# One transformer kernel: GpSimd work cut into quarters, projections moved in the slot table, stack and bias loads moved to ScalarE's queue

## Chip, cores and metric

The kernel runs on one core of one Trainium2 chip. The metric is device time in microseconds (us) of that core; smaller is better. Times of several executions are compared by their median.

## What is computed

For each of 16 sequences (batches) of 512 rows and 512 columns, the reference computes a finite-difference step, a conditioned transformer layer, an expert adapter with a layer norm, and a rotation:

```python
x = _L0_cond_ref(...)                      # differences of x, relu
emb = silu(_sin_emb(timestep)) @ W_ada + b_ada; scale, shift = split(emb)
x = _ln(src) * (1.0 + scale) + shift
q, k, v = (x @ W + b for each), 16 heads of 32
scores = q k^T / sqrt(32) + attention_bias; scores = where(src_mask, -inf, scores)
ctx = softmax(scores) @ v
x = x + (ctx @ Wo + bo)
h = _ln(x) * g2 + beta2
y = x + _gelu2(h @ W1 + b1) @ W2 + b2      # 512 -> 2048 -> 512
hidden = gelu(y @ down_W^T + down_b)       # 512 -> 128
hidden = hidden @ expert_W[id]^T + expert_b[id] + domain_emb[id]
z = _ln(hidden @ up_W^T + up_b + y) * ln_gamma + ln_beta
out = rotate pairs of columns of z by (theta, phi)
```

The attention bias is 16 x 16 x 512 x 512 floats and streams from device memory. Large products are computed as three passes over a high and a low part of each operand.

## The kernel before

`layers` first computes what batch 0 needs, then walks a table of time slots, 64 for each batch. A slot is one 128x512 block of attention scores (one head, one tile of 128 queries). Sixteen slots are one group of four heads; a batch has four groups. Every engine runs the same loop over slots `s` of step `n` in its own program order and waits on semaphores; the constants at the top of the file say in which slot each further piece of work stands. Step `n` computes the attention of batch `n`, everything behind attention for batch `a = n - 1`, and the input, Q/K of the first group and V for batch `c = n + 1`. So steps 1 to 14 have the same content; step 0 has no `a`, step 15 has no `c`, and step 16 has `a` alone.

The work of a slot, in order of dependence: TensorE makes a score block three slots ahead (`score_block`, L919 and the mask product L920, one PSUM bank); VectorE adds the bias and takes the row minimum (`score_step`, L1106); ScalarE takes the exponential (`exp`, L738); TensorE transposes it into one PSUM bank (`turn_block`, L928, bank `turned`); ScalarE copies that out (`copy_turned`, L746); and every fourth slot TensorE multiplies four transposed blocks by V (`pv`, L949). Each bank is single, so a score block waits for VectorE's read of the one before, and a transpose for ScalarE's copy of the one before.

Around these stand, by slot: the last context part and the output projection (`o_fill`, slots 3 to 6), its layer norm and transposition (slots 4 to 10, "Z" in the names: `middle`, L1065, L882, L819, L822, L1155), sixteen feed-forward steps (`ff1` in odd slots 11 to 41, `ff2` in even slots 14 to 44), the Q/K projections of groups 1 to 3 (slots 0 and 2, 16 and 18, 30 and 32) and of the next batch's group 0 (45 and 47), the next input's transposition (`input_turn`, slots 36 to 39, through the bank `turned`, with a wait of `turn_block` for VectorE's read, L1083), the adapter (slots 44 to 54), the four V projections (50, 52, 54, 56), layer norm of the result (55), GpSimd's gain, offset and four sine products over the whole 128x2048 tile (behind slot 55, L701 to L710), and VectorE's rotation (62, L1210). `scale_context` (L1125) stands in the second slot of each group and waits for the `pv` of that same slot.

Before a group starts, Q and K parts in `parts` are copied by DMA within SBUF into `stack`, one head at a time (`load_stack`): four transfers of 32 partitions and 128 KB for a head, issued in the slots 9 to 12 of the group before. `score_block` of head `j` waits for them. ScalarE's `q_hi`, which overwrites `parts`, waits for the last of them.

SyncE's queue issues, in this program order within a slot: stack copies, a bias load (256 rows of 2 KB for two blocks, behind the wait that their buffer is transposed), the next input, masks and the store of a result, and weights (`load_split`, 512 KB each, as soon as the six-deep ring has room). GpSimd's other large operations are the bias rows added to whole 128x2048 tiles: L687 (`b2`, slot 8), L695 (`up_b`, slot 44) and L718 (`bo`, slot 40).

Of the kernel before, what the change touches and what calls it, by code (L numbers as in the profile page):

```python
# [16 lines left out]
F32 = mybir.dt.float32  # L17
# [34 lines left out]
QK_AT = ((45, 47), (0, 2), (16, 18), (30, 32))  # L52
CTX_LAST_AT, O_AT, Z_TURN_AT = 1, 3, 8
FF1_AT, FF2_AT = 11, 14
LOAD_X_AT, STATS_AT, ADAPT_AT, EXPERT_AT, X_TURN_AT = 8, 18, 26, 20, 36
# [380 lines left out]
def layers(nc, keep, prepare_with, x1, mask, bias, ada_rows, split_w, expert_T, Wq, bq, Wk, bk, Wv, bv, Wo, bo, W1, b1, W2, b2, g2, beta2,  # L436
# [3 lines left out]
    with ExitStack() as ctx:  # L440
# [43 lines left out]
        o_full, o_read, z_ready, z_turned, z_wide, z_hi, z_lo, res_biased = (  # L484
            sem(n) for n in ("o_full", "o_read", "z_ready", "z_turned", "z_wide", "z_hi", "z_lo", "res_biased"))
# [4 lines left out]
        normed, affine, sined, out_ready = (sem(n) for n in ("normed", "affine", "sined", "out_ready"))  # L490
# [79 lines left out]
        with nc.Block() as block:  # L570

            @block.sync
            def _(sp):
                def load_stack(gg, j):

                    if gg:
                        sp.wait_ge(score_full, 16 * (gg - 1) + 12 + j + 1)
                    sp.wait_ge(qk_hi, 2 * gg + 2)
                    sp.wait_ge(qk_lo, 2 * gg + 2)
                    for quad, (q, step) in enumerate(((0, 2), (1, 1), (0, 3), (1, 2))):  # L580
                        sp.dma_start(stack[DH * quad:DH * (quad + 1), j, :, :].bitcast(F32),  # L581
                                     parts[DH * j:DH * (j + 1), q:q + step + 1:step, :].bitcast(F32)).then_inc(stack_in[j], 16)

# [31 lines left out]
                for j in range(HG):  # L615
                    load_stack(0, j)
# [3 lines left out]
                for n in range(B + 1):  # L620
                    a, c = n - 1, n + 1
                    for s in range(SLOTS):
                        t = SLOTS * n + s
                        i = s % 16
# [14 lines left out]
                        if s == 1 and n >= 2:  # L639
                            sp.wait_ge(out_ready, 2 * (n - 1))  # L640
# [3 lines left out]
                sp.wait_ge(out_ready, 2 * B)  # L644
# [4 lines left out]
            def _(pool):  # L649
# [14 lines left out]

                pool.wait_ge(keep["ident_in"], 16)
# [8 lines left out]
                pool.tensor_tensor(xin[0][:], xin[0][:], bcast(row["bo"]), ALU.add).then_inc(xin_biased, 1)  # L674
                for slot in (-2, -1):
                    split_lo(slot)
                for n in range(B + 1):
                    a, c = n - 1, n + 1
                    for s in range(SLOTS):
                        t = SLOTS * n + s  # L680
                        split_lo(t)
                        if a >= 0:
                            if O_AT <= s < O_AT + TB:
                                root(var_z, rstd_z, TB * a + s - O_AT + 1, s - O_AT)
                            if s == Z_TURN_AT:
                                pool.wait_ge(z_ready, a + 1)
                                pool.tensor_tensor(res[:], res[:], bcast(row["b2"]), ALU.add).then_inc(res_biased, 1)  # L687
# [5 lines left out]
                            if s == Y_AT:  # L693
                                pool.wait_ge(y_read, TB * a + TB)
                                pool.tensor_tensor(res[:], tok[:], bcast(row["up_b"]), ALU.add).then_inc(y_biased, 1)  # L695
# [3 lines left out]
                            if s == NORM_AT:  # L699
                                pool.wait_ge(normed, 2 * a + 1)  # L700
# [10 lines left out]
                        if c < B:  # L711
# [4 lines left out]
                            if s == X_TURN_AT + KB:  # L716
                                pool.wait_ge(x_turned, KB * c + KB)
                                pool.tensor_tensor(xin[c % 2][:], xin[c % 2][:], bcast(row["bo"]), ALU.add).then_inc(xin_biased, 1)  # L718
# [614 lines left out]
```

## Time and profile before

| | us |
|---|---|
| median of 3 runs | 4827.24 (4826.14 to 4832.1) |
| profiled execution, its time | 4833.72 |
| its span, first to last instruction | 4831.9 |
| TensorE matmul busy in that span | 4177.3 |
| one step of the slot table (the window from 2283.0 to 2549.6) | 266.6 |

The busy time of an engine is a share of the whole span; what bounds a stage is read from the waits in it. A wait is listed as the engine and line that waited, what released it, and the sum, count and longest of these waits. In the timeline, a line is one instruction or several merged (xN), and the bracket is the idle time of its engine just ahead of it and what ended that.

### The profile page before, as it was taken

What the parts mean: (1) busy time and instruction counts of PE and PEld (TensorE: products, weight loads), DVE (VectorE), ACT (ScalarE), POOL (GpSimd) and SP (SyncE); (2) the same over time, 40 slices, a digit from 0 to 9 for tenths busy, and PEclk for the clock granted to TensorE, in tenths of its full rate; (3) what the DMA queues carried; (4) which work ended last, traced back from release to release, by engine and by line L of the source; (5) the groups of instructions that cost most, each with busy time, mean ns of one, the idle gap of its engine ahead of it and who ended that gap; (6) DMA issues with size and microseconds to landing.
All of it is one profiled execution on the core that took longest, in us unless ns stands there. A gap on an engine that the chain in (4) does not pass through costs nothing.

```text
span 4831.9 us, 70103 instructions
## 1 busy us (share of the span) xinstructions
PE 4177.3 (86%) x25329; PEld 3062.8 (63%) x25720; DVE 2653.0 (55%) x5144; ACT 2039.9 (42%) x4344; POOL 798.3 (17%) x477
## 2 busy tenths in 40 slices
PE   6994679898888989898988989898989989898977
PEld 3442457676666757676766767676767667676755
DVE  8993445555545555555555555555555555555453
ACT  0001455445444454444444444544454444445441
POOL 0002022302002020302021121202020210203021
PEclk9997899999999999999999999999999999998998
DMA  3325667676766666676757666666757576666643
GB/s 121 106 97 153 191 205 242 192 227 185 214 178 207 214 185 202 188 229 178 228 175 212 198 206 209 200 193 173 234 180 226 179 208 203 203 212 177 206 127 100
DMA packets 398996, 914.01 MB, mean 189 GB/s; under 512 B 46000, under 2 KB 67296, under 8 KB 398656
## 3 DMA queue, kind: packets, MB, share of 16 engines
q1 hardware_dynamic: 389696, 891.67, 60.9%
q10 hardware_dynamic: 8448, 16.78, 0.9%
q8 instruction: 210, 3.44, 0.3%
q0 software_dynamic: 512, 1.05, 0.1%
q14 instruction: 130, 1.06, 0.1%
HBM read 715.94 MB, written 58.79 MB: 160 GB/s over the span
## 4 chain that ended last, share of the span: by engine, by line
PE 63%; DMA 8%; SPq 6%; DVE 5%; ACT 4%; issue 3%; POOL 1%; another core or an unknown queue 0%; POOLq 0%; ACTq 0%; DVEq 0%
PE bank L861 44%; DMA stack<-parts 8%; PE bank L928 7%; SPq L581 5%; PE bank L919 4%; PE bank L949 4%; ACT probT L746 2%; PE bank L920 2%; PE bank L882 1%; PE bank L1000 1%; PE bank L935 1%; DVE prob L1106 1%; SPq L508 1%; DVE parts L1098 1%; ACT prob L738 1%
## 5 line engine op out<-in xcount | busy, mean ns | idle before, releaser
L746 ACT ACTIVATE probT<-bank 128x512 f32<-128x512 f32 x1024 | 610.1, 596 | 1844.6 <-PE bank L928 1841.9
L1106 DVE CUSTOM_DVE_ANT_0 prob<-bank,prob 128x512 f32<-128x512 f32 x1024 | 704.3, 688 | 869.2 <-remote 391.7
L861 PE MATMUL bank<-zT,w 128*128 128x512 f32 x3072 | 817.5, 416 | 51.6 <-issue 44.9
L861 PE MATMUL bank<-w,gparts 128*128 128x512 f32 x3072 | 781.8, 403 | 55.2 <-DVE gparts L1161 54.7
L928 PE MATMUL bank<-ident,prob 128*128 128x128 f32 x4096 | 642.7, 281 | 138.3 <-ACT probT L746 87.3
L738 ACT ACTIVATE prob<-prob,low 128x512 f32<-128x512 f32 x1024 | 733.0, 716 | 45.8 <-DVE low L1106 45.3
L861 PEld LDWEIGHTS bank<-zT,w 128*128 128x128 f32 x3072 | 591.0, 195 | 190.4 <-issue 59.0
L928 PEld LDWEIGHTS bank<-ident,prob 128*128 128x128 f32 x4096 | 514.4, 145 | 297.5 <-issue 96.6
L919 PE MATMUL bank<-stack 128*128 128x512 f32 x1024 | 514.4, 502 | 214.1 <-DMA stack<-parts 98.5
L861 PEld LDWEIGHTS bank<-w,gparts 128*128 128x128 f32 x3072 | 571.4, 189 | 174.0 <-issue 61.3
L861 PE MATMUL bank<-xT,w 128*128 128x512 f32 x1536 | 419.6, 425 | 10.2 <-DVE xT L1083 8.1
L663 POOL TENSOR_TENSOR rstd<-var,minus_half 128x1 f32<-128x1 f32 x192 | 118.2, 616 | 1737.2 <-DVE var L543 1737.1
L919 PEld LDWEIGHTS bank<-stack 128*128 128x128 f32 x1024 | 199.3, 195 | 307.8 <-issue 172.8
L1167 DVE TENSOR_SCALAR gel<-bank,b_col 128x512 f32<-128x512 f32 x256 | 192.2, 751 | 347.7 <-PE bank L861 340.5
L861 PEld LDWEIGHTS bank<-xT,w 128*128 128x128 f32 x1536 | 311.1, 204 | 82.3 <-issue 9.9
L920 PE MATMUL bank<-mask_add,mask_eye 128*128 128x512 bf16 x633 | 260.9, 412 | 0.0
L829 ACT ACTIVATE gel<-gel 128x512 f32<-128x512 f32 x256 | 160.1, 625 | 177.9 <-DVE gel L1167 177.5
L718 POOL TENSOR_TENSOR xin<-xin,bo_row 128x2048 f32<-128x2048 f32 x15 | 72.6, 4841 | 961.2 <-PE bank L882 961.2
L861 PE MATMUL bank<-w,zT 128*128 128x512 f32 x768 | 200.6, 411 | 18.0 <-DVE zT L1129 18.0
L949 PE MATMUL bank<-probT,V_main 128*32 128x128 f32 x6144 | 210.1, 278 | 0.0
L920 PEld LDWEIGHTS bank<-mask_add,mask_eye 128*128 128x128 bf16 x1024 | 101.4, 99 | 165.4 <-issue 125.8
L861 PE MATMUL bank<-w,xT 128*128 128x512 f32 x768 | 203.0, 414 | 0.0
(175 smaller groups left out, 5021.7 us busy)
## 6 DMA issues: line engine op xcount, KB each, us to landing
w<-split_w SPq DMA_DIRECT2D x720, 512.0 KB, 4.4
prob<-in_fside_Bx16xSxS SPq DMA_DIRECT2D x512, 512.0 KB, 4.2
stack<-parts SPq DMA_DIRECT2D x1024, 128.0 KB, 6.5
split_w<-w SPq DMA_DIRECT2D x48, 512.0 KB, 3.3
field<-in_x SPq DMA_DIRECT2D x16, 1024.0 KB, 5.3
x<-total ACTq DMA_DIRECT2D x16, 1024.0 KB, 5.9
xin<-x SPq DMA_DIRECT2D x16, 1024.0 KB, 10.4
out<-tok SPq DMA_DIRECT2D x16, 1024.0 KB, 7.7
```

The costliest lines, as they stand in the source:

```text
L581: sp.dma_start(stack[DH * quad:DH * (quad + 1), j, :, :].bitcast(F32), parts[DH * j:DH * (j + 1), q:q + step + 1:step, :].bitcast(F32)).th ...
L663: pool.tensor_tensor(rstd[:, q:q + 1], var[:, q:q + 1], minus_half[:, q:q + 1], ALU.pow).then_inc(done, 1)
L738: act.activation(prob[:, m % PROBS, :], prob[:, m % PROBS, :], ACT.Exp, bias=low[:, i:i + 1], scale=-1.0, accum_out=total[:, gg % 2, i:i + ...
L746: act.activation(probT[:, m % TURNED, :], turned[:], ACT.Copy).then_inc(turn_copied, 1)
L829: act.activation(gel[:, 0, :], gel[:, 1, :], ACT.Tanh, scale=1.702).then_inc(f_tanh, 1)
L861: mm = te.matmul(dst, stat(hs, k), mov(hm, k), start=start and n == 0, stop=stop and n == count - 1)
L919: te.matmul(score[:], stack[:, j, 0, q * P:(q + 1) * P], stack[:, j, 1, :], start=True, stop=False)
L920: te.matmul(score[:], mask_eye[:], mask_add[:, q, :], start=False, stop=True).then_inc(score_full, 1)
L928: mm = te.transpose(turned[:, k * P:(k + 1) * P], prob[:, m % PROBS, k * P:(k + 1) * P], ident[:])
L949: mm = te.matmul(context[DH * j:DH * (j + 1), q * P:(q + 1) * P], held, probT[:, (HG * quad + j) % TURNED, k * P:(k + 1) * P], start=k == ...
L1106: v.tensor_tensor_reduce(prob[:, m % PROBS, :], score[:], prob[:, m % PROBS, :], -1.0, MIN_START, ALU.add, ALU.min, low[:, i:i + 1]).then_ ...
L1167: v.tensor_scalar(gel[:, 1, :], proj[:], col["b1"][:, f:f + 1], 0.5, ALU.add, ALU.mult).then_inc(f_wide, 1)
```

## The change

It changes five things.

- GpSimd's additions and products over 128x2048 tiles become four over 128x512 each, in slots of their own (`B2_AT`, `BO_AT`, `UP_B_AT`, and one behind each quarter of `UP_AT`), and VectorE's normalisation and rotation follow by quarters.
- The Q/K projections of group 1 move from slots 0 and 2 to 7 and 9; V projections from 50, 52, 54, 56 to 49, 51, 54, 58; `up` from 51, 51, 53, 53 to 52, 53, 55, 56. `scale_context` moves one slot later, except at the end of a batch.
- The next input is transposed in slots 36, 38, 40 and 42 through the bank `proj`, which Q/K projections and `ff1` use too; `turn_block` no longer waits for it.
- In the Z stage VectorE makes two of the four products with `g2` (`z_raised`) that ScalarE made.
- `load_stack` and the bias loads move from SyncE's program to ScalarE's; the stack of group 1 is loaded from slot 10, not 9. SyncE keeps weights, inputs, masks and stores.

```diff
-QK_AT = ((45, 47), (0, 2), (16, 18), (30, 32))
+QK_AT = ((45, 47), (7, 9), (16, 18), (30, 32))
+STACK_AT = (9, 10, 9, 9)
+X_TURN_AT = (36, 38, 40, 42)
-V_AT, UP_AT = (50, 52, 54, 56), (51, 51, 53, 53)
-V_BANK, UP_BANK = (1, 2, 3, 2), (3, 0, 1, 0)
-NORM_AT, ROTATE_AT = 55, 62
+V_AT, UP_AT = (49, 51, 54, 58), (52, 53, 55, 56)
+V_BANK, UP_BANK = (1, 2, 1, 2), (3, 0, 3, 0)
+BO_AT, B2_AT, UP_B_AT = (43, 44, 50, 51), (13, 15, 17, 19), (45, 46, 47, 48)
+ROTATE_AT = (57, 59, 61, 62)
...
             def _(sp):
-                        if 16 - LEAD - HG <= i < 16 - LEAD and n < B and (t // 16 + 1) < G * B:
-                            load_stack(t // 16 + 1, i - (16 - LEAD - HG))
-                        if s % 2 and t + 7 < BLOCKS:
-                            sp.wait_ge(turn_full, block_entry(t) + 1)
-                            load_bias(sp, (t + 7) // 2)
...
             def _(pool):
-                                pool.tensor_tensor(res[:], res[:], bcast(row["b2"]), ALU.add).then_inc(res_biased, 1)
+                            if s in B2_AT:
+                                q = B2_AT.index(s)
+                                pool.wait_ge(z_ready, TB * a + q + 1)
+                                add_row(res[:, q, :], res[:, q, :], "b2", res_biased)
...
+                            for q in range(TB):
+                                if s == UP_AT[q] + 1:
+                                    pool.wait_ge(normed, TB * a + q + 1)
+                                    pool.tensor_tensor(tok[:, q, :], tok[:, q, :], row["gamma"][:], ALU.mult).then_inc(gained, 1)
...
             def _(act):
+                def load_stack(gg, j):
+                    if gg:
+                        act.wait_ge(score_full, 16 * (gg - 1) + 12 + j + 1)
+                    act.wait_ge(qk_hi, 2 * gg + 2)
+                    act.wait_ge(qk_lo, 2 * gg + 2)
+                    for quad, (q, step) in enumerate(((0, 2), (1, 1), (0, 3), (1, 2))):
+                        act.dma_start(stack[DH * quad:DH * (quad + 1), j, :, :].bitcast(F32),
+                                     parts[DH * j:DH * (j + 1), q:q + step + 1:step, :].bitcast(F32)).then_inc(stack_in[j], 16)
...
                         if t < BLOCKS:
                             copy_turned(t)
+                        if s % 2 and t + 7 < BLOCKS:
+                            load_bias(act, (t + 7) // 2)
...
                             ctx_hi_part(n, s - CTX_AT)
+                        gg = t // 16 + 1
+                        if n < B and gg < G * B and 0 <= s % 16 - STACK_AT[gg % G] < HG:
+                            load_stack(gg, s % 16 - STACK_AT[gg % G])
                         split_hi(t)
...
             def _(te):
-                        te.wait_ge(qk_full, 2 * G * b)
-                    turn(turned if b else sums[k], xin[b % 2], k, x_turned)
+                    if b:
+                        await_proj()
+                        filled["x"] = KB * b + k + 1
+                    turn(proj if b else sums[k], xin[b % 2], k, x_turned)
...
-                            if c < B and X_TURN_AT <= s < X_TURN_AT + KB:
-                                te.wait_ge(x_lo, KB * c + s - X_TURN_AT + 1)
                             turn_block(t)
...
             def _(v):
-                        if s % 16 == 1 and 1 < t <= BLOCKS + 1:
+                        if (s == CTX_LAST_AT or s > 16 and s % 16 == 2) and 1 < t <= BLOCKS + 1:
                             scale_context(t // 16 - 1)
```

## Rows read from the trace of the kernel before

**Rows 1.** Page, top: busy us, share of the span and instructions of each engine.
```profile
PE 4177.3 (86%) x25329; PEld 3062.8 (63%) x25720; DVE 2653.0 (55%) x5144; ACT 2039.9 (42%) x4344; POOL 798.3 (17%) x477
```

**Rows 2.** Waits of TensorE: line, what released it, us in total, times, longest.
```profile
PE bank L919 <- DMA stack<-parts: 98.5, 72, 6.1
PE bank L928 <- ACT probT L746: 87.3, 145, 5.3
PE bank L919 <- DVE low L1106: 86.8, 76, 3.3
PE bank L861 <- DVE gparts L1161: 54.7, 33, 1.8
PE bank L928 <- DVE xT L1083: 46.0, 32, 1.4
PE bank L861 <- issue: 44.9, 45, 6.8
...
PE bank L919 <- issue: 28.8, 14, 4.3
...
PE bank L882 <- ACT probT L746: 12.9, 44, 0.5
```

**Rows 3.** Windows: slots 57 to 63, then one step; busy us, PEclk, DMA share, GB/s.
```profile
2260.50:2283.00 22.50, 13.10 (x107) 8.35 (x108) 14.09 (x21) 11.96 (x27) 18.53 (x8) 0.77 0.99 260
...
2283.00:2549.60 266.60, 236.35 (x1534) 180.08 (x1559) 143.15 (x305) 123.43 (x267) 45.88 (x26) 0.97 0.67 202
```

**Rows 4.** Timeline of slots 36 to 39: start us, us, engine, line.
```profile
2185.59 0.66 PE L928 MATMUL bank<-ident,prob 128*128 128x128 f32 x4 [1.44 <-DVE xT L1083]
```

**Rows 5.** Timeline of slots 33 and 34: VectorE, then TensorE.
```profile
2166.31 0.69 DVE L1125 TENSOR_TENSOR ctxT<-bank,scales 128x512 f32<-128x512 f32 x1 [1.62 <-PE bank L949]
...
2168.34 3.01 PE L861 MATMUL bank<-w,gparts 128*128 128x512 f32 x12 [1.75 <-DVE gparts L1161]
```

**Rows 6.** Timeline of the Z stage, slots 7 to 11.
```profile
2314.97 0.50 PE L919 MATMUL bank<-stack 128*128 128x512 f32 x1 [1.19 <-DVE low L1106]
...
2315.45 4.55 POOL L687 TENSOR_TENSOR res<-res,b_row 128x2048 f32<-128x2048 f32 x1 [0.74 <-DVE tok L1065]
...
2321.64 0.63 PE L928 MATMUL bank<-ident,prob 128*128 128x128 f32 x4 [1.41 <-ACT probT L746]
...
2324.98 4.57 PE L861 MATMUL bank<-zT,w 128*128 128x512 f32 x12 [2.24 <-issue]
```

**Rows 7.** Timeline of slots 57 to 63 and the start of slot 0.
```profile
2260.34 1.76 SPq L609 DMA_DIRECT2D w<-split_w  x4
...
2263.30 4.53 POOL L703 TENSOR_TENSOR tok<-tok,beta_row 128x2048 f32<-128x2048 f32 x1
...
2264.48 3.90 DVE L1129 SCALAR_TENSOR_TENSOR zT<-ctxT,bv_col,zT 128x512 fp32r<-128x512 f32 x1
...
2269.04 0.80 PE L919 MATMUL bank<-stack 128*128 128x512 f32 x1 [3.26 <-DVE low L1106]
...
2283.00 0.47 PE L919 MATMUL bank<-stack 128*128 128x512 f32 x1 [3.18 <-DMA stack<-parts]
```

**Rows 8.** DMA issues by line: ns min/median/max, first and last start.
```profile
L581 SPq DMA_DIRECT2D stack<-parts x1024: 560/602/2696, 456.5 to 4608.2; - x171
...
L508 SPq DMA_DIRECT2D prob<-in_fside_Bx16xSxS x512: 363/384/1696, 420.7 to 4640.3; - x171
...
L285 ACTq DMA_DIRECT2D x<-total x16: 366/366/395, 64.7 to 373.7; - x16
```

**Rows 9.** ScalarE by line: busy us, mean ns of one | idle before, releaser.
```profile
L746 ACT ACTIVATE probT<-bank 128x512 f32<-128x512 f32 x1024 | 610.1, 596 | 1844.6 <-PE bank L928 1841.9
```

**Rows 10.** GpSimd by line; and the last rotation of the timeline.
```profile
L703 POOL TENSOR_TENSOR tok<-tok,beta_row 128x2048 f32<-128x2048 f32 x16 | 72.9, 4554 | 1.3
...
L658 POOL TENSOR_TENSOR w<-raw,w 128x512 fp32r<-128x512 f32 x48 | 63.7, 1328 | 205.2 <-ACT w L730 205.2
...
4824.68 2.48 DVE L1210 SCALAR_TENSOR_TENSOR tok<-tok,scal,res 128x1024 f32<-128x1024 f32 x2 [16.35 <-POOL res L710]
```

More of the change, by code:

```diff
@@ L489, in layers @@
             sem(n) for n in ("down_full", "hid_wide", "hid_ready", "expert_full", "mixed", "up_full", "up_read"))
-        normed, affine, sined, out_ready = (sem(n) for n in ("normed", "affine", "sined", "out_ready"))
+        normed, gained, affine, sined, out_ready = (sem(n) for n in ("normed", "gained", "affine", "sined", "out_ready"))
         rows_of = lambda t, b: t[b:b + 1].rearrange("o (t p) c -> p (o t) c", p=P)
@@ L573, in _ @@
             def _(sp):
[L574 to L582, printed above, removed]
                 def load_ada(b):
@@ L638, in _ @@
                             load_mask(sp, c)
-                        if s == 1 and n >= 2:
-                            sp.wait_ge(out_ready, 2 * (n - 1))
+                        if s == 0 and n >= 2:
+                            sp.wait_ge(out_ready, 2 * TB * (n - 1))
                             sp.dma_start(rows_of(out, n - 2), tok[:]).then_inc(out_done, 16)
@@ L663, in root, with add_row @@
                     pool.tensor_tensor(rstd[:, q:q + 1], var[:, q:q + 1], minus_half[:, q:q + 1], ALU.pow).then_inc(done, 1)
+                def add_row(dst, src, name, done):
+                    pool.tensor_tensor(dst, src, row[name][:], ALU.add).then_inc(done, 1)
                 pool.wait_ge(keep["ident_in"], 16)
@@ L673, in _ @@
                 pool.wait_ge(x_turned, KB)
-                pool.tensor_tensor(xin[0][:], xin[0][:], bcast(row["bo"]), ALU.add).then_inc(xin_biased, 1)
+                for q in range(TB):
+                    add_row(xin[0][:, q, :], xin[0][:, q, :], "bo", xin_biased)
                 for slot in (-2, -1):
@@ L787, in _ @@
                     q_hi(0, 0, c)
+                for j in range(HG):
+                    load_stack(0, j)
                 for q in range(TB):
@@ L799, in _ @@
                             copy_scales(t // 16 - 1)
-                        if c < B and X_TURN_AT <= s < X_TURN_AT + KB:
-                            x_hi_part(c, s - X_TURN_AT)
+                        if c < B and s in X_TURN_AT:
+                            x_hi_part(c, X_TURN_AT.index(s))
                         if t + EXP_LEAD < BLOCKS:
@@ L1018, in _ @@
                             turn_scales(t // 16 - 1)
-                        if c < B and X_TURN_AT <= s < X_TURN_AT + KB:
-                            te.wait_ge(turn_copied, block_entry(t))
-                            input_turn(c, s - X_TURN_AT)
+                        if c < B and s in X_TURN_AT:
+                            input_turn(c, X_TURN_AT.index(s))
                         if a >= 0:
@@ L1082, in x_lo_part @@
                     v.wait_ge(x_hi, KB * b + k + 1)
[L1083 removed]
+                    v.tensor_tensor(xT[1][:, k, :], (proj if b else sums[k])[:], xT[0][:, k, :].bitcast(F32), ALU.subtract).then_inc(x_lo, 1)
                 def qk_wide(b, g, c):
```

132 lines of the change are left out of this document (61 added, 71 removed).

## Prediction

> **What bounds the kernel now.** I read the page first: TensorE's matmuls are busy for 4177.3 of 4831.9 us, 86%, and no other engine comes near [rows 1]. So about 650 us of TensorE's idle time is all that a new order can win, and the question is which waits make it. The list of TensorE's waits is the second view. Eight kinds carry most of it [rows 2]: score blocks for the stack copies (98.5 us) and for VectorE (86.8), transposes for ScalarE's copy (87.3), `ff2` for VectorE's `gparts` (54.7), transposes for the input's VectorE read (46.0), products before which no wait is shown (44.9, and 28.8 for score blocks), and the input's transposes for ScalarE (12.9). Third, windows of time: a step takes 266.6 us, with TensorE busy for 236.4; slots 57 to 63 alone take 22.5 us with 13.1 busy, a granted clock of 0.77, and the DMA engines busy at 0.99 while moving 260 GB/s [rows 3]. Fourth, the timeline of each such place, which gives the cause. There are 15 steps of about this form (step 0 and the last one are costed apart). The profiled execution took 4833.72 us, 6.5 more than the median of 4827.24; I sum against 4833.7 and take the 6.5 off at the end.
>
> **1. The input's transposes.** A transpose of a score block waits 1.44 us for VectorE's read of the input block in the same bank [rows 4]; over the kernel 46.0, and 12.9 for ScalarE's copy ahead of the input block [rows 2]. In `proj` the block is waited for only by the next `ff1`. Between stands an `ff2` of 3.01 us [rows 5], behind which ScalarE's copy (0.60, as in [rows 9]) and VectorE's subtraction finish with time left. Without that cover the wait would come back ahead of `ff1`. At most -58.9, at least 0; I take **-55**.
>
> **2. `scale_context` one slot later.** VectorE stands 1.62 us in front of L1125, because the `pv` it waits for is the last work of the same slot; `gparts` queues behind it, and `ff2` waits 1.75 us [rows 5]. One slot later that `pv` is long done. Its reader, the next group's `pv`, comes three slots on. At most -54.7 [rows 2]; I take **-50**.
>
> **3. The Z stage.** Here TensorE waits 1.19, 1.41 and 2.24 us, 4.84 a step [rows 6]: for VectorE, which waits for the last normalisation; for ScalarE, which is busy with Z's products; and for Z's low parts (the row says "issue", but the chain through ScalarE and VectorE ends just ahead of it). GpSimd's 4.55 us addition of `b2` runs through this stretch too. Two projections of about 3.0 us come in here, two products move to VectorE, and GpSimd's addition leaves. But VectorE must now read the second projection before it goes on with Z, so the chain (some seven operations of 0.6 to 0.8 us) starts later: I leave 2.0 us of wait, a gain of 2.8. In slots 0 to 3, which lose their projections, the copy of the scales and the chain from the last context to the output projection (VectorE 0.69 [rows 5], ScalarE 0.6 to 0.7, VectorE again) lie open: I take 1.5 us. Per step -1.3, in all **-20**; ends -73 (all of 4.84 gone) and +45 (nothing gained, one whole projection's cover of 3.0 lost).
>
> **4. Slots 57 to 63.** VectorE's L1129 takes 3.90 us while GpSimd's 128x2048 addition of 4.53 us runs, and the next score block waits 3.26 us for it [rows 7]. A quarter of such an addition is 1.14 us by its own row, and a 128x512 GpSimd operation elsewhere takes 1.33 [rows 10]; so VectorE's stall shrinks to about 1.3. GpSimd's whole chain stays some 16 us ([rows 10]: VectorE waits 16.35 for it), 4.1 a quarter, and the root of the third quarter now queues behind the products of two others. The rotation of that quarter stands at slot 61, so I cost this at nothing; were it late, VectorE would stand and score blocks with it.
>
> Then the stack copies: the last head's are waited for by 3.18 us [rows 7]. They queue behind four weight loads of 512 KB. In this window the DMA engines are full. Ahead of the last head's landing lie 2.1 MB of stack, 2.1 MB of weights and two bias loads, 1.05 MB: 5.2 MB, at 260 GB/s 20 us. After the change the fourth V projection stands at slot 58, so the weights are released later than the first two heads' copies, and they are in another queue.
>
> Against this stands ScalarE. It is busy for 11.96 of the 22.5 us [rows 3], and now issues 16 stack copies and 4 bias loads as well: 16 x 0.602 + 4 x 0.384 = 11.2 us by SyncE's rows; ScalarE's own sixteen issues took 0.366, of another shape [rows 8]. Together 23.1 us, as long as the stage is. I walked through it slot by slot, each copy of a transposed block behind the issues of the slot before, and the last head lands about 23 us after slot 57 begins, with the V projection of 3.0 us inside, which slot 56 no longer pays. So 22.5 + 3.0 - 23 = 2.5, with the VectorE stall gone perhaps 3 a step: **-45**. Ends: -7 a step, -105, if issuing hides in ScalarE's idle time and 18 to 19 us remain; +9.6 a step, +144, if all 16 issues come on top.
>
> The Trainium skill (DMA: Bandwidth & Descriptors, section Issuing engines are not separate DMA queues) says that DMAs of all issuing engines run on the same 16 DMA engines, and that issuing from several saves only issue time. By that rule this part is worth nothing and the whole sum is 45 smaller; it is rival B. The share of 0.99 agrees that no bandwidth is idle here; whether the order of landing changes, no row of before shows.
>
> **5. ScalarE elsewhere.** Behind each issue queue the exponential and the copy of the next block, and TensorE's next transpose waits for them. In feed-forward slots ScalarE has idle time: 1841.9 us ahead of L746, 1.8 a slot [rows 9], so the 2.4 us of a head's issues run over by 0.6 a slot, and a copy may be late by some 3 us before TensorE sees it. Nothing for slots 10 to 13 and 25 to 28. Slots 41 to 48 are short, and `q_hi` at 45 waits there on ScalarE for the last copy's landing: I take 2 us a step, **+30**; ends 0 and +144 (16 issues, all on the path). SyncE, rid of its waits, issues weights earlier; they are waited for nowhere in [rows 2], so this wins nothing.
>
> **6. The rest.** Step 0 has no feed-forward to hide issues: 12.7 us a group (16 x 0.602 + 8 x 0.384), mostly in idle time: **+10** (0 to +38). At the end VectorE waits 16.35 us for GpSimd [rows 10]; by quarters the chain starts with the first one: **-8** (-12 to 0). Clock: 0.77 over 22.5 us is 10 us at 1.2 GHz of the two levels, behind TensorE's idle time [rows 3]; since that stage keeps waits, I take one short stretch in the Z stage, **-12** (to -120, with all of it and that of the rest of a step).
>
> Sum: -55 - 50 - 20 - 45 + 30 + 10 - 8 - 12 = -150. 4833.7 - 150 - 6.5 = **4677 us**.
>
> **Rivals.** A, slower: ScalarE's issues become the bound. They do so where slots are shorter than its work: 10 to 13, 41 to 48, 57 to 63. All on the path, three stages cost 3 x 10.4 = 31 us a step (16 issues and two bias loads each); half of that over 15 steps is +233, against -135 of the parts other than 4 and 5: 4925 us. It decides from 9 us a step on. For it: the sum of 23.1 in 22.5 us. Against: 1.8 us idle a slot, and an issue can go out while an earlier operation still runs.
>
> B, smaller gain: the DMA engines, full in that window, deliver the last head at the same moment whichever queue it is in. Part 4 is 0: 4722 us. For it: 0.99 busy. Against: fewer bytes ahead of the first heads.
>
> C, larger gain: issuing hides, the last stage falls to the -105, part 5 is 0, the Z stage wins 60, and TensorE, never idle for long, keeps 2.4 GHz for another 80 of the 120: -55 - 50 - 60 - 105 + 10 - 8 - 80 = -348: 4479 us.
>
> D, the quarters don't free VectorE, since GpSimd is as long at work in all and meets more of its operations: part 4 turns to +30 and part 3 to 0: 4772 us.
>
> **How the numbers follow.** Forecast 0.48, A 0.13, B 0.18, C 0.16, D 0.05. A measurement of this kernel tells about 0.2%, 10 us, from no change. All but A are faster; A's smaller half-sizes fall near zero, so faster 0.83, within 0.2% 0.05, slower 0.12. The range reaches from 4530, half way into C, to 4840, which leaves most of A out.
>
> **What the profile would show.** Right: no waits of L928 on the input's subtraction; `gparts` waits near zero; no VectorE operation of 3.9 us; stack waits well under 98.5 us; the step near 257 us. ScalarE's share would be 42% as before, its queue showing 1024 + about 500 issues. Wrong: waits on ScalarE's L746 far over 87 us in slots 41 to 48 and 57 to 63 (A), stack waits unchanged (B), a clock near 1 in slots 57 to 63 (C), or VectorE operations drawn out many times by GpSimd (D).

## The result, and the profile after

The changed kernel takes **4914.65 us**, the median of runs from 4892.57 to 4922.35, against 4826.69 for the kernel before beside it: a ratio of 1.018 [1.014, 1.022], slower by 1.8%. The profiled execution took 4912.58 us with a span of 4910.8, 78.9 more than the span before. The forecast was 4677 and its range ended at 4840: the measured time lies above both.

The page's line of engines of the kernel after, to be laid beside [rows 1]:

```profile
PE 4240.5 (86%) x25720; PEld 3083.8 (63%) x25720; DVE 2703.0 (55%) x5272; ACT 2029.1 (41%) x4312; POOL 912.1 (19%) x909
```

It shows almost nothing: the same shares. Only GpSimd has visibly more work (912 against 798 us, in twice as many instructions). The list of TensorE's waits of the kernel after (line, releaser, us in total, times, longest) shows more beside [rows 2]:

```profile
PE bank L942 <- ACT probT L737: 146.2, 127, 4.4
PE bank L933 <- DVE low L1113: 132.9, 81, 6.2
PE bank L933 <- DMA stack<-parts: 132.4, 94, 5.7
...
PE bank L949 <- ACT probT L737: 35.6, 36, 2.0
...
PE bank L872 <- DVE gparts L1170: 11.0, 16, 1.0
...
PE bank L872 <- ACT V_last L781: 8.4, 1, 8.4
```

L942 was L928, L933 was L919, L872 was L861, L949 was L935, L737 was L746. Two kinds went as forecast: no transpose waits for the input's subtraction any more (46.0 before), and `gparts` fell from 54.7 to 11.0. Three others grew: the waits for ScalarE's copy from 87.3 to 146.2, for VectorE's reading of the scores from 86.8 to 132.9, for the stack copies from 98.5 to 132.4.

The windows of slots 57 to 63 of one step and of that whole step (us, busy us of the engines, granted clock, DMA share, GB/s) place part of it; the first answers to the first of [rows 3]:

```profile
2279.04:2310.69 31.65, 17.99 (x118) 12.05 (x119) 15.90 (x34) 11.20 (x27) 21.97 (x23) 0.70 0.68 190
...
2041.92:2310.69 268.77, 241.31 (x1558) 182.00 (x1559) 146.81 (x313) 122.26 (x265) 53.30 (x53) 0.94 0.66 199
```

The stage grew from 22.5 to 31.65 us, and the DMA engines, at 0.99 before, now stand idle for a third of it. The granted clock reads 0.77 and 0.70 in these two windows, but over steps 1 to 14 its mean in these slots is 0.74 before and 0.73 after, so the clock is not what made the stage longer. To see all stages I took the start of each score block in the traces and averaged the steps 1 to 14; the columns are slots of a step, in us, and all kernels of this study stand in one table:

```
                  1st score  step 0 | step   0-6   7-15  16-35  36-40  41-48  49-56  57-63
before              464.4     199.7 | 267.6  29.6  33.2   96.9   26.0   31.8   26.2   24.0
after               475.5     190.5 | 272.9  25.0  38.1   94.5   21.4   37.9   23.0   32.9
e1_roots_first      478.6     189.0 | 265.2  25.3  38.2   94.5   21.4   37.7   23.0   24.9
e2_sync_issues      467.9     179.9 | 265.2  25.7  36.5   94.6   21.4   32.3   23.0   31.6
e3_roots_sync       466.5     184.5 | 258.5  25.7  37.1   94.6   21.4   32.0   23.0   24.7
e4_before_scalar..  475.0     195.5 | 273.0  28.7  34.1   97.6   26.0   37.1   26.2   23.4
e5_roots_stack_act  479.3     184.0 | 267.2  25.7  39.0   94.5   21.4   37.4   23.0   26.1
e6_roots_bias_act   468.4     185.4 | 256.9  24.8  36.5   94.7   21.4   31.9   23.0   24.4
e7_weights_later    466.8     172.9 | 252.7  27.1  36.7   94.6   21.4   31.4   23.0   18.4
e8_q_later          479.5     184.8 | 266.0  25.0  38.4   94.8   21.4   38.0   23.0   25.3
e9_weights_bias     467.1     177.6 | 253.3  28.0  36.9   94.7   21.4   31.6   23.0   17.7
```

Three things moved with their work: two projections, some 6.1 us, from 0-6 to 7-15; one V projection, some 3.1 (one in the trace of the kernel after took 3.14), from 49-56 to 57-63; one input transpose, 0.66 [rows 4], from 36-40 to slot 42. With these set right, 36-40 won 3.9 us and 16-35 won 2.4; slots 0-15 came out even; **41-48 lost 5.4 and 57-63 lost 5.8**. Those two, and the first score block, 11 us later, are what has to be explained. (Fourteen steps of 5.3 more, the first score 11.1 later, step 0 shorter by 9.2, step 15 longer by 7.2, mainly in its slots 57 to 60, and the time behind the last score shorter by 4.6 make up the 78.9 within rounding.)

**Slots 57 to 63.** The timeline of the kernel after, where slot 57 ends (start, us, engine, line, operation, idle time before it):

```profile
2278.22 0.16 DVE L546 TENSOR_SCALAR var<-agg 128x1 f32<-128x1 f32 x1
...
2278.84 1.49 POOL L554 TENSOR_SCALAR mask_add<-mask 128x512 bf16<-128x512 uint8 x1
...
2280.30 1.28 POOL L692 TENSOR_TENSOR tok<-tok,gamma_row 128x512 f32<-128x512 f32 x1
...
2281.66 1.26 POOL L650 TENSOR_TENSOR tok<-tok,beta_row 128x512 f32<-128x512 f32 x1
...
2285.56 1.19 POOL L647 TENSOR_TENSOR rstd<-var,minus_half 128x1 f32<-128x1 f32 x2
2286.16 0.55 DVE L1072 TENSOR_SCALAR tok<-res,agg,rstd 128x512 f32<-128x512 f32 x1 [5.38 <-POOL rstd L647]
...
2287.37 0.80 PE L933 MATMUL bank<-stack 128*128 128x512 f32 x1 [6.15 <-DVE low L1113]
```

The third quarter's variance is ready at 2278.4. Its root on GpSimd starts at 2285.56, behind a mask addition (1.49) and the second quarter's products (from 2280.30 to 2285.6). VectorE stands 5.38 us in `normalise` for it, the next score block's reduction stands behind that, and TensorE waits 6.15 us. No single operation is long any more (the 3.90 us of [rows 7] is gone); GpSimd's *order* took the place of its *length*.

**The issues.** The issues' durations in the kernel after (ns: least, median, most), beside [rows 8]:

```profile
L772 ACTq DMA_DIRECT2D stack<-parts x1024: 572/618/1842, 456.3 to 4685.8; - x171
```

And ScalarE by line (count, busy us, mean ns, idle us before with the releasers), beside [rows 9]:

```profile
L729 ACT ACTIVATE prob<-prob,low 128x512 f32<-128x512 f32 x1024 | 733.2, 716 | 486.4 <-issue 248.5 <-DVE low L1113 205.8 <-PE bank L934 22.9
L737 ACT ACTIVATE probT<-bank 128x512 f32<-128x512 f32 x1024 | 606.8, 593 | 1495.9 <-PE bank L942 1491.7
```

The length of an issue is as estimated (0.618 against 0.602). What the row of the exponential, L729, shows is what an issue does: in 248.5 of the 486.4 us that it stood idle, ScalarE waited for no other engine ("issue"), and the timeline has its own issues there. In the kernel before, its row has no such part:

```profile
L738 ACT ACTIVATE prob<-prob,low 128x512 f32<-128x512 f32 x1024 | 733.0, 716 | 45.8 <-DVE low L1106 45.3
```

The timeline of the kernel after at the start, where 16 stack copies are issued ahead of V's copies, shows it bare:

```profile
456.29 10.57 ACTq L772 DMA_DIRECT2D stack<-parts  x16
466.91 0.49 ACT L780 ACTIVATE V_main<-bank 128x384 f32<-128x384 f32 x1 [11.76 <-issue]
...
467.71 7.98 PE L872 MATMUL bank<-w,xT 128*128 128x512 f32 x24 [8.42 <-ACT V_last L781]
```

ScalarE computes nothing for 10.57 us, and TensorE waits 8.42 for the V copy behind. That is most of the later first score. In slots 43 to 48 of a step it looks so:

```profile
2235.96 0.58 ACT L737 ACTIVATE probT<-bank 128x512 f32<-128x512 f32 x1
2236.07 1.92 ACTq L772 DMA_DIRECT2D stack<-parts  x3
...
2238.04 0.72 ACT L729 ACTIVATE prob<-prob,low 128x512 f32<-128x512 f32 x1 [1.50 <-issue]
...
2243.59 0.47 PE L933 MATMUL bank<-stack 128*128 128x512 f32 x1 [1.90 <-DMA stack<-parts]
...
2247.31 0.63 ACT L752 ACTIVATE parts<-wide 128x512 fp32r<-128x512 f32 x1 [7.97 <-DMA stack<-parts]
...
2252.40 0.63 PE L949 MATMUL bank<-ident,scales 128*128 128x128 f32 x4 [2.05 <-ACT probT L737]
```

An issue may begin while the operation ahead of it still runs (the first one here at 2236.07, the copy ahead of it ends at 2236.54), but the operation behind it starts only when the issue is over (2236.07 + 1.92 = 2237.99, the exponential at 2238.04). At 2247.31 `q_hi`, which writes over the buffer that the copies read, has stood 7.97 us until the last of them landed. Two causes offer themselves for 41-48, the issues' length and the copies' landing, and one row can't part them.

In slots 57 to 63 TensorE stands right behind the issues (kernel after, the same step as above):

```profile
2297.59 1.91 ACTq L772 DMA_DIRECT2D stack<-parts  x3
...
2299.55 0.72 ACT L729 ACTIVATE prob<-prob,low 128x512 f32<-128x512 f32 x1 [1.49 <-issue]
...
2300.99 1.08 PE L942 MATMUL bank<-ident,prob 128*128 128x128 f32 x4 [2.30 <-ACT probT L737]
```

### The profile page after: what moved, and what is told of

Its sections match the earlier page's. It is cut to its first block, busy times and chain, and to the rows that moved or that the text cites. A ratio compares the mean times of both kernels' runs of the same rounds, so it can differ in the third digit from the quotient of the medians.

```text
span 4910.8 us, 71478 instructions
## 1 busy us (share of the span) xinstructions
PE 4240.5 (86%) x25720; PEld 3083.8 (63%) x25720; DVE 2703.0 (55%) x5272; ACT 2029.1 (41%) x4312; POOL 912.1 (19%) x909
## 4 chain that ended last, share of the span: by engine, by line
PE 58%; DMA 11%; ACTq 5%; DVE 5%; POOL 5%; ACT 5%; issue 3%; SPq 0%; DVEq 0%; POOLq 0%
PE bank L872 39%; DMA stack<-parts 9%; PE bank L942 6%; ACTq L772 5%; PE bank L933 4%; PE bank L963 3%; PE bank L934 3%; ACT probT L737 2%; PE bank L895 1%; POOL res L699 1%; PE bank L949 1%; POOL tok L650 1%; POOL tok L692 1%; ACT prob L729 1%; DVE prob L1113 1%
## 5 line engine op out<-in xcount | busy, mean ns | idle before, releaser
L737 ACT ACTIVATE probT<-bank 128x512 f32<-128x512 f32 x1024 | 606.8, 593 | 1495.9 <-PE bank L942 1491.7
L729 ACT ACTIVATE prob<-prob,low 128x512 f32<-128x512 f32 x1024 | 733.2, 716 | 486.4 <-issue 248.5
L872 PE MATMUL bank<-zT,w 128*128 128x512 f32 x3072 | 802.1, 410 | 22.7 <-issue 19.5
L872 PE MATMUL bank<-w,gparts 128*128 128x512 f32 x3072 | 787.2, 405 | 11.5 <-DVE gparts L1170 11.0
L942 PE MATMUL bank<-ident,prob 128*128 128x128 f32 x4096 | 652.5, 284 | 158.9 <-ACT probT L737 146.2
L933 PE MATMUL bank<-stack 128*128 128x512 f32 x1024 | 521.5, 509 | 265.9 <-DVE low L1113 132.9
L942 PEld LDWEIGHTS bank<-ident,prob 128*128 128x128 f32 x4096 | 523.2, 147 | 347.5 <-ACT prob L729 148.8
L872 PEld LDWEIGHTS bank<-zT,w 128*128 128x128 f32 x3072 | 578.9, 190 | 165.9 <-issue 40.3
L872 PEld LDWEIGHTS bank<-w,gparts 128*128 128x128 f32 x3072 | 574.3, 190 | 135.0 <-issue 19.7
L933 PEld LDWEIGHTS bank<-stack 128*128 128x128 f32 x1024 | 202.0, 197 | 363.0 <-issue 190.0
L934 PE MATMUL bank<-mask_add,mask_eye 128*128 128x512 bf16 x1024 | 423.0, 413 | 0.0
L872 PE MATMUL bank<-xT,w 128*128 128x512 f32 x1536 | 399.7, 410 | 8.6 <-DVE xT L1090 7.6
L872 PEld LDWEIGHTS bank<-xT,w 128*128 128x128 f32 x1536 | 295.3, 193 | 76.2 <-issue 9.4
L650 POOL TENSOR_TENSOR xin<-xin,bo_row 128x512 f32<-128x512 f32 x64 | 94.0, 1489 | 1072.0 <-PE bank L895 1072.0
L872 PE MATMUL bank<-w,xT 128*128 128x512 f32 x768 | 230.2, 456 | 8.4 <-ACT V_last L781 8.4
L1170 DVE TENSOR_TENSOR gparts<-gel,gparts 128x512 fp32r<-128x512 f32 x256 | 190.8, 745 | 41.1 <-ACT gparts L842 40.9
L872 PE MATMUL bank<-w,zT 128*128 128x512 f32 x768 | 200.0, 410 | 10.1 <-DVE zT L1136 9.6
```

What stands on the lines that cost most here:

```text
L650: pool.tensor_tensor(dst, src, row[name][:], ALU.add).then_inc(done, 1)
L729: act.activation(prob[:, m % PROBS, :], prob[:, m % PROBS, :], ACT.Exp, bias=low[:, i:i + 1], scale=-1.0, accum_out=total[:, gg % 2, i:i + ...
L737: act.activation(probT[:, m % TURNED, :], turned[:], ACT.Copy).then_inc(turn_copied, 1)
L872: mm = te.matmul(dst, stat(hs, k), mov(hm, k), start=start and n == 0, stop=stop and n == count - 1)
L933: te.matmul(score[:], stack[:, j, 0, q * P:(q + 1) * P], stack[:, j, 1, :], start=True, stop=False)
L934: te.matmul(score[:], mask_eye[:], mask_add[:, q, :], start=False, stop=True).then_inc(score_full, 1)
```

## Experiments

Times are medians; the kernel before took 4833.0 us beside e1 to e4, 4845.6 beside e5 to e8, 4841.0 beside e9; ratios are to it. Beside the changed kernel it took 4826.7, so a difference between the changed kernel and an experiment is good to some 10 us.

**e1: the roots ahead of the products.** On the changed kernel; the products of the last three quarters stand behind the roots that VectorE waits for.

```diff
-ROTATE_AT = (57, 59, 61, 62)
+ROTATE_AT = (57, 61, 62, 63)
+GAIN_AT = (53, 56, 57, 58)
...
-                                if s == UP_AT[q] + 1:
+                                if s == GAIN_AT[q]:
                                     pool.wait_ge(normed, TB * a + q + 1)
```

> The changed kernel, but GpSimd makes the gain, offset and sine products of the quarters 1 to 3 only behind the four roots (slots 56, 57, 58; rotations at 57, 61, 62, 63). Theory R (the root of the third quarter queues behind two quarters of products, and VectorE with the score blocks behind it): the 6.2 us wait of the score block behind slot 57 falls under 1 us in each step, slots 57 to 63 from 32.9 to about 27 us, the time from 4914 to 4800 to 4850 us. Theory S (ScalarE's issues alone make the loss): the wait only moves to the stack copies and to ScalarE in slots 58 to 63, and the time stays within 25 us of 4914.

**e2: both kinds of issue back to SyncE.** On the changed kernel; the parts on GpSimd and in the slot table stay.

```diff
             def _(sp):
+                def load_stack(gg, j):
...
+                        gg = t // 16 + 1
+                        if n < B and gg < G * B and 0 <= s % 16 - STACK_AT[gg % G] < HG:
+                            load_stack(gg, s % 16 - STACK_AT[gg % G])
+                        if s % 2 and t + 7 < BLOCKS:
+                            sp.wait_ge(turn_full, block_entry(t) + 1)
+                            load_bias(sp, (t + 7) // 2)
...
             def _(act):
...
-                            load_bias(act, (t + 7) // 2)
...
-                            load_stack(gg, s % 16 - STACK_AT[gg % G])
```

> The changed kernel, but stack and bias loads are issued by SyncE, as before the change; all else as changed. Theory S: slots 41 to 48 fall from 37.9 us to 32 to 34, the first score block comes about 10 us earlier (464 instead of 475 us), and the time falls from 4914 to 4800 to 4840 us. Theory R alone: the wait of 6.2 us stays, slots 41 to 48 lose at most 2 us, and the time stays within 40 us of 4914.

**e3: both.**

> Both edits together: roots ahead of the products, and stack and bias loads issued by SyncE. If both theories hold and their costs lie in different slots, the gains add: 4690 to 4750 us, clearly below 4827. If the two are one cost seen twice, it comes no lower than the better of the two single edits, 4800 to 4840 us.

**e4: ScalarE's issues alone, on the kernel before.**

> The kernel before with one part of the change alone: stack and bias loads issued by ScalarE. Theory S: slots 41 to 48 grow by 5 to 7 us a step and the start by 10 us, the time from 4827 to 4900 to 4950 us. Theory R alone: within 40 us of 4827. A gain, below 4800 us, would say that the second queue helps and that the loss comes from the other parts.

Measured: e1 **4798.0** (0.992 [0.989, 0.996]), e2 **4770.4** (0.986 [0.981, 0.990]), e3 **4680.5** (0.967 [0.963, 0.972]), e4 **4910.7** (1.015 [1.010, 1.020]). So against the changed kernel the order on GpSimd is worth 117 us, the issues 144, both 234, a little under their sum of 261. In e1 the place of the 6.15 us wait reads (timeline of e1, the same root, then the score block):

```profile
2248.14 1.19 POOL L648 TENSOR_TENSOR rstd<-var,minus_half 128x1 f32<-128x1 f32 x2
...
2249.95 0.49 PE L934 MATMUL bank<-stack 128*128 128x512 f32 x1 [0.91 <-DVE low L1114]
```

and 57-63 falls from 32.9 to 24.9, with the issues still on ScalarE. In e2 they are gone from ScalarE, and 41-48 falls from 37.9 to 32.3, the first score from 475.5 to 467.9, while 57-63 stays at 31.6. Each cause has its main cost in a stage of its own; e3 has neither cause. e4 shows the issues on a kernel without the other parts: +78 us, 5.3 of it a step in 41-48 and 10.6 at the first score. Its waits of TensorE:

```profile
PE bank L927 <- ACT probT L728: 162.9, 199, 4.5
PE bank L918 <- DMA stack<-parts: 67.8, 51, 3.9
```

The copies do come sooner than before (67.8 against 98.5 [rows 2]), and slots 57-63 are 0.6 us shorter; TensorE's 75.6 us more of waits for ScalarE outweigh that.

**e5 and e6: one kind of issue each.** Both have e1's order. e5 leaves the stack copies on ScalarE and gives the bias loads to SyncE; e6 the other way round.

```diff
 e5, on e1
             def _(sp):
...
+                        if s % 2 and t + 7 < BLOCKS:
+                            sp.wait_ge(turn_full, block_entry(t) + 1)
+                            load_bias(sp, (t + 7) // 2)
...
             def _(act):
...
-                        if s % 2 and t + 7 < BLOCKS:
-                            load_bias(act, (t + 7) // 2)
```

> e1 (roots first, both streams on ScalarE) took 4798 us and e3 (both on SyncE) 4680.5: 117 us between them. Here the stack copies alone stay on ScalarE, the bias loads go from SyncE. Theory S: the 1024 stack issues (mean 0.66 us) and the second part of the queries' projection, which ScalarE holds until the copies out of the same buffer have landed, cost nearly all of it: 4780 (4765 to 4800), slots 41 to 48 near 37.5 us a step, TensorE's waits on the turned probabilities still over 100 us. Theory T (every issue costs by its length alone, 1024 x 0.66 against 508 x 0.41): 4765, in between. Theory B (the bias loads are the dearer stream, since one stands in every second slot): under 4730.

> The other half: the bias loads alone on ScalarE (508 of 0.41 us in all, 15 in 30 slots), the stack copies by SyncE, roots first. Theory S: 4695 (4680 to 4710), slots 41 to 48 near 32 us, the first score near 467 us as in e3. Theory T: 4712. Theory B: over 4750. If the queue of SyncE was what held the copies in e3 (160 us of waits on them), taking 512 loads of 512 KB out of it should make those waits shorter: under 130 us, and the time may fall below 4680.

Measured: e5 **4830.8** (0.998 [0.996, 1.000]), e6 **4666.2** (0.962 [0.958, 0.966]). The stack copies are the dear ones: against e3 (0.967 [0.963, 0.972]) they cost some 150 us, while the bias loads on ScalarE cost nothing and may win a little (e6 is 14 us under e3; the intervals meet). That goes beyond every theory: issues are not paid by their length. One of 0.37 us between the operations of a slot is covered; four of 0.62 in a row are not. In the trace of the kernel after, behind the first score, 447 of the 668 us of stack issues fall into time in which ScalarE computes nothing, but 0.8 of the 208 us of bias loads. That e5 is slower than e1, by some 30 us, I had not expected either. Its waits of TensorE for the copies, first e5, then e1:

```profile
PE bank L935 <- DMA stack<-parts: 164.5, 109, 5.9
```

```profile
PE bank L934 <- DMA stack<-parts: 133.6, 88, 6.1
```

The copies' median time to landing is 6.6 us in e5 and 5.7 in e1; why it grows when SyncE issues the bias loads stays open.

**e8: the landing or the issues?** On e1; the projections of slots 45 and 47 stand one slot later, so that `q_hi` comes when the copies have landed.

```diff
-QK_AT = ((45, 47), (7, 9), (16, 18), (30, 32))
+QK_AT = ((46, 48), (7, 9), (16, 18), (30, 32))
```

> As e1 (4798 us, both streams on ScalarE, roots first), with the two projections of slots 45 and 47 one slot later (46 and 48), so that the second part of the queries, which ScalarE writes over the buffer the stack copies read, waits one slot longer after the last copy is issued. Theory W (the landing of that copy is what holds ScalarE in slots 46 to 48): TensorE's waits on the turned probabilities fall from 134 to under 70 us, slots 41 to 48 from 37.7 to near 33.5 us a step, 4735 (4715 to 4760). Theory I (the lengths of the issues in ScalarE's line hold it, wherever the copy lands): slots 41 to 48 stay over 36.5 us, 4780 to 4815.

Measured: **4810.1** (0.993 [0.991, 0.995]), no gain over e1. From ScalarE's waits of e1:

```profile
ACT prob L730 <- issue: 258.1, 149, 3.6
ACT parts L753 <- DMA stack<-parts: 109.6, 21, 8.8
```

From those of e8, where the wait of `parts` is no longer in the list:

```profile
ACT prob L730 <- issue: 269.9, 154, 3.3
```

The wait of 109.6 us for the landing went, and TensorE's for ScalarE did not (134.4 and 146.1): 41-48 stays at 38.0. In e8's timeline it is the issues, at slot 45:

```profile
2204.40 2.55 ACTq L773 DMA_DIRECT2D stack<-parts  x4
...
2207.00 0.72 ACT L730 ACTIVATE prob<-prob,low 128x512 f32<-128x512 f32 x1 [2.53 <-PE bank L935]
...
2208.44 0.63 PE L943 MATMUL bank<-ident,prob 128*128 128x128 f32 x4 [2.16 <-ACT probT L738]
```

(The row names L935 as the releaser of the exponential, but the issues end at 2206.95, just ahead of it.) But the move also took the projection out of slot 45, which had covered those issues, so e8 puts one wait in place of another and does not tell which of the two held ScalarE before it.

The traces can be read further. I followed each of TensorE's waits for ScalarE back to the last idle stretch of ScalarE (0.15 us or more) ahead of the operation that ended the wait, and took what ended that stretch; with TensorE's own waits for the copies beside it, in us a step, mean of steps 1 to 14:

```
                 waits for ScalarE, behind                 waits for
                 the landing   its issues   anything else  the copies
slots 41-48
before               1.3           0            0.4           0.2
after                3.8           0.1          0.3           1.4
e1                   3.1           0.1          0.3           1.9
e2                   1.6           0            0.4           0.2
e8                   0             2.1          2.9           0.6
slots 57-63
after                0             4.7          0.3           3.7
e1                   0             4.3          0.3           3.4
e3                   0             0            1.8           7.6
```

By this reading it is the landing that costs in slots 41 to 48 of the kernel after, and hardly the length of the issues; in slots 57 to 63 the issues hold TensorE themselves. The copies land later there because they are issued later: ScalarE's program has them at the end of its slot, and it comes to the four heads' issues 3.0 to 3.6 us behind SyncE (for the last head 16.2 us after slot 41 begins in the kernel after, 13.2 in e2); the last head lands at 27.4 instead of 22.8. TensorE's busy time in these slots is 2.1 us longer as well, at a mean granted clock of 0.93 (0.99 in e2). With SyncE's issues `q_hi` still stands for the landing, but for less:

```profile
ACT parts L770 <- DMA stack<-parts: 61.8, 17, 10.9
```

That the issues on ScalarE make the loss is shown by e2, e4, e5 and e6; that they make it in 41-48 through the landing is read from the traces, and no run here changes the landing alone.

**e7: weights behind the copies.** On e3; SyncE issues the four weight loads of slot 58 in slot 61.

```diff
                         store_split(t)
-                        load_split(t)
+                        if s != 58:
+                            load_split(t)
+                        if s == 61:
+                            load_split(t - 3)
```

> As e3, but the four weight loads of 512 KB that SyncE issues in slot 58 are issued behind the fourth stack copy of slots 57 to 60, in slot 61. In e3 TensorE waited 5.0 us in slot 62 and 2.6 us in slot 63 of a step for the last heads' copies. Theory Q (the copies stand behind 2 MB of weights in SyncE's queue or share the DMA engines with them): most of the 7.6 us goes, slots 57 to 63 from 24.7 to near 19 us a step, 4600 us (4580 to 4640). Theory L (a copy lands some 5 us after its issue whatever stands beside it, and four slots with little TensorE work are shorter than that): no change, 4680 within 15.

Measured: **4604.6** (0.951 [0.947, 0.955]), as theory Q said: 5% faster than the kernel before. The timeline of e3 in slots 58 to 63:

```profile
2194.66 2.10 SPq L613 DMA_DIRECT2D w<-split_w  x4
...
2196.86 3.35 SPq L585 DMA_DIRECT2D stack<-parts  x4
...
2200.98 2.61 SPq L585 DMA_DIRECT2D stack<-parts  x4
...
2207.63 0.77 PE L935 MATMUL bank<-stack 128*128 128x512 f32 x1 [5.91 <-DMA stack<-parts]
...
2211.88 0.77 PE L935 MATMUL bank<-stack 128*128 128x512 f32 x1 [2.17 <-DMA stack<-parts]
```

Two heads' copies stand behind 2 MB of weights. In e7 the weights are last (timeline of e7, the same slots):

```profile
2156.57 5.32 SPq L585 DMA_DIRECT2D stack<-parts  x8
...
2162.63 2.52 SPq L585 DMA_DIRECT2D stack<-parts  x4
...
2166.51 2.26 SPq L613 DMA_DIRECT2D w<-split_w  x4
...
2170.38 0.47 PE L938 MATMUL bank<-stack 128*128 128x512 f32 x1 [2.31 <-DMA stack<-parts]
...
2173.60 0.49 DVE L1219 SCALAR_TENSOR_TENSOR tok<-tok,scal,res 128x256 f32<-128x256 f32 x1 [4.62 <-POOL res L722]
```

The waits for copies fall from 160.4 to 49.3 us, and the stage's window (e3, then e7) shows what comes with it:

```profile
2187.02:2211.88 24.86, 13.97 (x118) 9.30 (x119) 16.21 (x34) 11.56 (x27) 22.34 (x23) 0.86 0.94 246
```

```profile
2151.87:2170.38 18.51, 13.06 (x119) 8.84 (x119) 15.43 (x32) 11.52 (x27) 17.90 (x18) 1.00 0.85 222
```

TensorE keeps the higher level, 2.4 GHz, throughout this window (1.00; over steps 1 to 14 the mean in these slots is 0.85 in e3 and 0.98 in e7), and its busy time falls by 0.9 us for the same work.

**e9: e7 with the bias loads on ScalarE.** e6's gain on top of e7's.

> e7 (weight loads of slot 58 behind the stack copies, all by SyncE, roots first: 4605 us) with the bias loads back on ScalarE, as in e6, which was 14 us under e3. In e7 TensorE waited 2.2 us in slot 0 and 1.8 in slot 63 of a step, 1.05 + 2.21 of it for the last score to be read by VectorE; VectorE itself waited 61 us for GpSimd's products of the last rotations. Theory P (the rotations of the last two quarters hold VectorE, whatever loads the bias): those waits stay, and the time is e7's less e6's gain, 4590 (4575 to 4605). Theory D (the bias load, queued behind the deferred weights, comes last): slot 0's wait falls under 1 us, 4550 (4535 to 4570).

Measured: **4612.0** (0.952 [0.949, 0.956]), the same as e7. Theory P has the mechanism, not the time (4575 to 4605): the last line of e7's timeline, VectorE waiting for GpSimd's products of the last rotation, is still there. VectorE's waits of e9:

```profile
DVE tok L1218 <- POOL res L719: 73.6, 19, 4.6
```

TensorE waits 2.6 us a step for VectorE in slot 0 (mean of steps 1 to 14; 2.0 in e7). By these rows GpSimd now ends this stage, and a bias load that comes sooner won nothing: slots 57-63 are 0.7 us shorter than in e7 and slots 0-6 0.9 longer. That e6's 14 us would come on top was wrong.

## Why the prediction was wrong, step by step

Per-step figures are from the table above, times 15 as in the prediction.

- **Parts 1 and 2 were right.** 36-40 won 3.9 us a step, 59 in all (predicted 55). The `gparts` wait lost 43.7 of 54.7 (predicted 50); 16-35 won 36.
- **Part 3 was right in its pieces.** Slots 0-15 are 0.3 us longer, where 1.3 of gain was forecast: 5 us instead of -20. Slots 0-6 lost 1.5 beside the two projections, as taken. Slots 7-15 won 1.2 instead of 2.8, but with the issues back on SyncE they won 2.8 (e2) and 2.2 (e3); the rest belongs to part 5.
- **Part 4 failed, at one sentence.** "I cost this at nothing" was said of the third quarter's root behind the products of the others, on the ground that its rotation stands at slot 61. But the rotation was the wrong reader: `normalise` of that quarter, at slot 56, waits for the root on VectorE, and the scores are reduced behind it. The prediction wrote down the queue and looked for its victim in the wrong slot. Measured: 117 us (e1). VectorE's stall did not shrink to 1.3 but is 5.38 us, and TensorE's wait behind it went from 3.26 us [rows 7] to 6.15. A quarter of GpSimd's products took 5.3 us (2280.30 to 2285.6), not 4.1.
- **The rest of part 4 had nearly the right time, but by the wrong term.** The walk through ScalarE's queue gave 23 us for slots 57-63. With the root out of the way (e1) the stage takes 24.9 with the V projection inside; before it took 24.0 without, so 2.2 us a step were won (predicted 3). But the second queue, which the walk credited, won nothing: issuing from SyncE takes 24.7 (e3). What ScalarE's queue saved in waits for copies (3.4 against 7.6 us a step) its issues took (4.3 against none). What was won, by the traces, is VectorE's stall, to which the walk gave only the step from 2.5 to 3: TensorE's waits for VectorE in this stage are 3.6 us a step before and 0.9 in e1. That the sum came near was luck.
- **Part 5 was mis-sized.** +2 a step was taken for 41-48; it is 5.4, 81 us, and 5.3 in e4 on the kernel before. The mechanism that it named, `q_hi` standing on ScalarE for the last copy's landing, is the one that the traces show. What it left out is that ScalarE also comes to the issues later than SyncE did, so that the last head lands 4.6 us later (27.4 against 22.8 in e2), for `q_hi` and for the score blocks; and the granted clock of these slots fell from 0.98 to 0.93. The overrun of 0.6 a slot, on which the working dwelt, holds TensorE for 0.1 us a step here. Slots 10 to 13, put at nothing, lie in 7-15, which cost 1.6 (38.1 after, 36.5 in e2), again with waits for copies (3.1 and 1.6 us a step).
- **Part 6.** Step 0 got shorter by 9 where +10 was forecast, but the first score came 11 later: `load_stack(0, j)` moved ahead of V's copies, a place that the prediction did not look at (with the issues on SyncE again, e2, 7.6 of the 11 are gone). At the end the wait for GpSimd fell from 16.35 [rows 10] to 2.29, and the time behind the last score block from 183.6 to 179.0 (predicted 8 less).
- **The clock went the other way.** The mean granted clock fell from 0.948 to 0.937 instead of rising; it is 0.954 in e3 and 0.966 in e7. In slots 7 to 15, where the forecast put its gain, it did rise, from 0.93 to 0.98; it fell in 41 to 48, from 0.98 to 0.93, where TensorE's waits grew from 1.9 to 5.6 us a step. A forecast of its gain depends on that of the waits and falls with them.

The last rotation of the kernel after, for the point on [rows 10]:

```profile
4905.13 0.88 DVE L1214 SCALAR_TENSOR_TENSOR tok<-tok,scal,res 128x256 f32<-128x256 f32 x2 [2.29 <-POOL res L700]
```

Of the rivals, A named the right time (4925) by a mechanism that is half of it: ScalarE's issues cost 144 us (e2), just past the 135 (9 a step) from which A was to decide. But steps 1 to 14 hold only 7.7 of it each, mainly in 41-48 and little in 57-63 (1.3); the rest lies at the first score, in step 0 and in step 15. That is one half of the loss; the other was GpSimd's order. e3, without both faults, takes 4680.5, beside the forecast of 4677. That is no proof of the sum: e3 leaves out the move of the issues, so part 5 is not in it.

B was right about the queue. From slot 57 on, the last head's copies land 8.5 us after their issue from ScalarE's queue (e1) and 8.6 from SyncE's, behind the weights (e3), but 3.9 with the weights put behind them (e7; means of steps 1 to 14); the DMA engines were busy at 0.94 in e3's window and 0.85 in e7's. What counted was the bytes asked for ahead of the last head, not the engine that issues. Here the Trainium skill (DMA: Bandwidth & Descriptors, section Issuing engines are not separate DMA queues) agrees: issuing from several engines at once saves only the time of issuing. It adds that this time is usually small beside the DMA itself. By the trace an issue of 0.62 us is small beside a landing of 5.7, and yet 1024 of them on an engine that computes cost some 150 us (e5 against e3).

## What to carry to other kernels

Before moving DMA issues to an engine that computes, count them by run, not by share: here an issue held the next operation of ScalarE, so single short ones under a running operation were free and four in a row were not, however idle the engine was on average. Ask too when that engine's program will come to the issue: at the end of ScalarE's slot it came 3 us later, and what waits for the landing paid for it. Cutting a long operation into pieces shortens the longest stall only if the pieces' order on that engine is checked against every reader, and the reader to look for is the first wait on the result, not the last use. When a copy is late, first look at what has been asked of the DMA engines ahead of it: moving 2 MB of weights behind it was worth 76 us (e3 to e7), where issuing the copies from ScalarE had cost 150.

## What was not expected of the hardware

A DMA issue on ScalarE starts under the running operation, but nothing behind it starts until it is over: 16 issues took 10.57 us, and the next operation stood 11.76 us in all. The same stack copy took a median of 4.5 us to land with all loads on SyncE (e3), 5.7 with both kinds on ScalarE (after) and 6.6 with the copies alone on ScalarE (e5); but it took 6.5 in the kernel before, also with all loads on SyncE, so the issuing engine does not decide it, and the runs don't say what does. And between e3 and e7, with equal work, slots 57 to 63 went from a granted clock of 0.86 to 1.00 in the windows shown (0.85 to 0.98 in the mean), once a wait of 5.91 us ahead of the last blocks was gone.
